# A graph network on one core: who zeroes two PSUM banks in each turn of phase 4

## The chip, the core and the metric

The kernel runs on one core of a Trainium2 chip. Its metric is the time of one execution in microseconds of the device, as the median of several runs. The core has five engines with their own instruction queues: TensorE (PE, matmuls; its weight loads are shown as PEld), VectorE (DVE), ScalarE (ACT), GpSimd (POOL) and SyncE (SP, which issues most transfers here). They wait for each other by semaphores. Matmuls write into PSUM, which has eight banks of 512 float32 columns; ACT and DVE can read and write it too.

## The reference, cut to what matters

There are 50000 nodes with 128 features and 50000 edges, sorted by their destination. Four graph layers follow each other, each on a layer norm and a relu of `x` and each added to `x`. The change lies in the third layer:

```python
def sage_conv(h, W_self, W_neigh, b):
    agg = segment_sum(h[src], dst, num_segments=N) / deg
    return h @ W_self + agg @ W_neigh + b
h = relu(sage_conv(x, W_self1, W_neigh1, b1))      # 128 -> 256
return sage_conv(h, W_self2, W_neigh2, b2)         # 256 -> 128
```

The kernel multiplies `h` by both second weights ahead of the second sum, so that one half of the product (`T1`) becomes the table from which the next phase gathers, and the other half (`T2`) the state to which its sums are added.

## The kernel before, in words

Nodes are held in 392 blocks of 128 rows, in the order of their in-degree, and four blocks make a group. A phase is a loop over 98 turns, one for each group, two in an iteration (`Fori`, parity `b`). There are six such phases, one for each sum over edges. In each turn an engine does one step of each of several stages, with lags: a part `(lag, do)` of `staggered` works on group `n - lag` in turn `n`, and the order of the list is the order of its instructions. All engines do this on their own, and semaphore counts hold them together.

The sum over edges is the *walk*, on TensorE (`walk`, lines 935 to 968). POOL gathers rows of a table into `M`, a ring of 32 tiles of 128 edges. A window is 8 steps, each one tile against one block: a matmul of the one-hot matrix `OH` (made by DVE) with a tile, accumulated (`start=False`) into one quarter of a PSUM bank. Banks 0 to 2 are a ring of groups whose sums are still growing. A window that moves on by one or two groups needs one or two banks that are zero at its start. The table `tab_p` holds for each window which two banks are to be zeroed ahead of it: those of the ring that become new, or else a spare bank (4 or 6, by the parity of the window), where the zeros do no harm as long as nobody needs what is in it. Banks 4 and 6 take the output of this phase, so the zeroing waits until that of the group five turns back has been copied out (`copied(4, 5)`: `s_t1` counts ACT's copies of `T1`, `s_t2` DVE's additions into `T2`). Zeroing is done by two matmuls of `zero_h` with `start=True` (line 956). Then TensorE waits for the one-hots (`oh_ready`) and the tiles (`tiles_ready`) and does the 8 steps (line 965), which the chip runs as 16 matmuls, as each one in float32 is two.

In the phase called 4 (the walk with `ph = 3`, the stage names with `d = 4`) a turn is:

- TensorE: walk of m; `out4` of m-4 (line 1002, 8 matmuls of 256 columns into banks 4 and 6); `turn_rows` of m-2 (line 883, four transposes into bank 3); `hidden4` of m-3 (lines 990 and 991, four matmuls of 512 columns into banks 5 and 7).
- ACT: `sums` of m (two copies of banks into the ring `AG`, counted in `ev_act`); `product` of m-4 (two copies of half of banks 4 and 6 into `T1`, counted in `s_t1`; it waits for the stores of the group two turns before, `st`); `turned` of m-2 (bank 3 into `HT`, `s_ht`); `hidden4` of m-3 (two relus of banks 5 and 7 into `H`, `s_hid`). All its plain copies have the line of the helper `copy`, 653.
- DVE: one-hots, `pre4` (`AG` scaled into `HO`, which TensorE transposes), the addition into `T2` (line 1361) and a bias into `XB` (line 1380).
- SP: stores of `T1` (four, line 401) and `T2` (line 410), loads of `XB` and `Z` (line 419).

A wait stands in the code as `need(engine, semaphore, value)`; `stand` is an instruction on which a wait can rest. The values of a table are read on an engine by `entries`, a load from SBUF into registers (line 283) on the engine's own sequencer.

Of the kernel before, what the change touches and what calls it, by code (L numbers as in the profile page):

```python
# [25 lines left out]
ds = bass.ds  # L26

P = 128
# [9 lines left out]
US = 8  # L38
STEPW = 2 * US
WINS = STEPS // US  # L40
# [11 lines left out]
W4 = Q4 * P  # L52
# [31 lines left out]
def staggered(eng, parts, chain=None, links=0):  # L84

    most = max(lag for lag, _ in parts)
    first = max(1, (most + 3) // 2)
    for n in range(2 * first):  # L90
        for lag, do in parts:
            if n >= lag:
                do(*divmod(n - lag, 2))
    with eng.Fori(first, TURNS) as i:
        if chain:
            chain.turn(i, 2 * links, first)
        for b in range(2):
            for lag, do in parts:
                back, parity = divmod(b - lag, 2)
                do(i + back, parity)  # L100
        if chain:
            chain.over(TURNS)
    for n in range(GROUPS, GROUPS + most):
        for lag, do in parts:
            if n - lag < GROUPS:
                do(*divmod(n - lag, 2))


def program(nc, a, out):
    with ExitStack() as ctx, ExitStack() as early:  # L110
# [6 lines left out]
        def sem(name):  # L117
            return ctx.enter_context(nc.semaphore(name))
# [29 lines left out]
        zero_h = sb("zero_h", [P, W4], F16)  # L148
# [3 lines left out]
        tab_p = sb("tab_p", [1, WINS, STEPW], I32)  # L152
# [70 lines left out]
        banks = ctx.enter_context(nc.psum_tensor("banks", [P, 8 * W4], F32))  # L223
        ps = [banks[:, k * W4:(k + 1) * W4] for k in range(8)]
# [14 lines left out]
        s_rel = sem("walk_ready"); s_wt = sem("weights_turned"); s_ezero = sem("message_tail_zeroed"); s_tq = sem("message_steps_stored"); s_steps = sem("message_steps_loaded")  # L239

        tiles_ready = sem("tiles_ready"); win_done = sem("windows_done"); oh_ready = sem("onehots_ready")
        ev_act = sem("sums_copied")
        chunk_in = [sem(f"chunk_gathered{k}") for k in range(RING // GC)]
        idx_own = sem("indices_copied")
        paced = sem("paced")
# [15 lines left out]
        def at(d, w):  # L261
            return GROUPS * sum(ONE[w][:d])
# [5 lines left out]
        def need(eng, s, value):  # L268

            if not isinstance(value, int) or value > 0:  # L270
                eng.wait_ge(s, value)

        def settled(eng, d):

            for what, sems in (("st", st), ("sv", sv), ("sh", sh)):
                for k in range(2):
                    need(eng, sems[k], turns(d + 1, what))

        why = "counts of edges and blocks bound every entry"

        def entries(eng, table, n, most):
            return [nc.s_assert_within(v, 0, most, skip_runtime_bounds_check_because=why) for v in
                    nc.values_load_multi_w_load_instructions(table, engines=[eng.engine], min_val=0, max_val=most,  # L283
                                                             skip_runtime_bounds_check_because=why)[1]]
# [23 lines left out]
        def stand(eng):  # L308

            eng.sem_inc(paced, 1)  # L310
# [340 lines left out]
        def _(act):  # L651
# [36 lines left out]
            def turned(d):  # L688

                def do(i, b):  # L690
                    g = 2 * i + b
                    act.wait_ge(s_tr, g + (at(d, "tr") + 1))
                    if d in (4, 6):
                        need(act, s_mma, g + (at(d, "mma") - 1))
                    elif d != 3:
                        need(act, s_mm, g + (at(d, "mm") - 1))
                    if d in (3, 5):
                        need(act, sh[b], turns(d, "sh", i))
                    stand(act)
                    copy(HT[:, b, :], pt).then_inc(s_ht, 1)  # L700
                return do

            def product(d):

                def do(i, b):
                    g = 2 * i + b
                    act.wait_ge(s_mm, g + (at(d, "mm") + 1))
                    need(act, st[b], turns(d, "st", i))
                    stand(act)
                    from_ = [q(ps[6 + b] if d == 0 else ps[4 + 2 * b])] if d < 2 else half_of(d, b, 0)  # L710
                    for part, bank in zip(parts_of(d, T1[:, b, :]), from_):
                        last = copy(part, bank)
                    last.then_inc(s_t1, 1)
                return do

            def sums(ph):

                def do(i, b):
                    w = 2 * i + b
                    spot = entries(act, tab_a[0:1, ds(w, 1), :].rearrange("o w k -> o (w k)"), 4, (AGR - 1) * W4)  # L720
                    spot[0:2] = [nc.s_assert_within(x, 0, 2 * W4, skip_runtime_bounds_check_because=why) for x in spot[0:2]]
                    act.wait_ge(win_done, w + (WINS * ph + 1))
                    need(act, s_pre, w + (at(ph + 1, "pre") - 2))
                    need(act, ev_act, w + WINS * ph)
                    stand(act)
                    copy(AG[:, ds(spot[2], W4)], banks[:, ds(spot[0], W4)])
                    copy(AG[:, ds(spot[3], W4)], banks[:, ds(spot[1], W4)]).then_inc(ev_act, 1)
                return do
# [27 lines left out]
            def hidden4(i, b):  # L756
# [4 lines left out]
                nc.scalar.activation(H[:, b, 0, :], ps[5], ACT.Relu, bias=b1col[:, 0:1])  # L761
                nc.scalar.activation(H[:, b, 1, :], ps[7], ACT.Relu, bias=b1col[:, 1:2]).then_inc(s_hid, 1)  # L762

            settled(act, 3)
            staggered(act, [(0, sums(3)), (4, product(4)), (2, turned(4)), (3, hidden4)])
            settled(act, 4)
            staggered(act, [(5, product(5)), (4, turned(5)), (3, normed(5, Z)), (0, sums(4)), (2, deviations(5, (s_pre, at(5, "pre"))))])

# [27 lines left out]
        def _(pe):  # L796
            mm = nc.tensor.matmul
# [24 lines left out]
            for k in range(Q4):  # L822
                last = mm(ps[2][0:BC, k:k + 1], deg[:, k * BC:(k + 1) * BC], ones[:, 0:1], start=True, stop=True)
            last.then_inc(s_cnt, 1)
            pe.wait_ge(s_deg, 3)
            for t, (k, src_) in enumerate(((6, deg), (7, dego))):
                for c in range(Q4):
                    last = nc.tensor.transpose(ps[k][0:BC, c * P:(c + 1) * P], src_[:, c * BC:(c + 1) * BC], ident[:, :])
# [3 lines left out]
            for c in range(Q4):  # L832
                last = mm(ps[3][0:BC, c * BC:(c + 1) * BC], ones[0:BC, 0:BC], diag[:, c, :], start=(c == 0), stop=False, skip_group_check=True)
# [8 lines left out]
            for k in range(2):  # L842
                for c in range(Q4):
                    last = mm(ps[4 + k][:, c * BC:(c + 1) * BC], ones[0:BC, :], diag[:, c, :],
                              start=(c == 0), stop=False, skip_group_check=True)
# [62 lines left out]
            for kind in range(3):  # L908
                w = TABW[kind]
# [25 lines left out]
            def walk(ph, unused=None):  # L935
                if ph == 5:
                    pe.wait_ge(s_steps, 16)
                need(pe, ev_act, WINS * ph)
                need(pe, s_t1, at(ph + 1, "t1"))
                need(pe, s_t2, at(ph + 1, "t2"))  # L940
                for k in range(3):
                    mm(ps[k], zero_h[:, 0:P], zero_h[:, :], start=True, stop=False, skip_group_check=True)

                def do(i, b):
                    w = 2 * i + b
                    v = nc.values_load_multi_w_load_instructions(
                        tab_p[0:1, ds(w, 1), :].rearrange("o w k -> o (w k)"), engines=[pe.engine], min_val=0, max_val=1 << 28,
                        skip_runtime_bounds_check_because=why)[1]
                    rows_at = [nc.s_assert_within(x, 0, (RING - 1) * P if ph < 5 else (US - 1) * P, skip_runtime_bounds_check_because=why) for x in v[0:8]]
                    sums_at = [nc.s_assert_within(x, 0, 11 * P, skip_runtime_bounds_check_because=why) for x in list(v[8:13]) + [x & 2047 for x in v[13:16]]]  # L950
                    fresh_at = [nc.s_assert_within(x >> 16, 0, 7 * W4, skip_runtime_bounds_check_because=why) for x in (v[14], v[13])]
                    need(pe, ev_act, w + WINS * ph)
                    if unused is not None:
                        unused(i, b)
                    for k in range(2):
                        mm(banks[:, ds(fresh_at[k], W4)], zero_h[:, 0:P], zero_h[:, :], start=True, stop=False, skip_group_check=True)  # L956
                    pe.wait_ge(oh_ready, w + (WINS * ph + 1))
                    if ph < 5:
                        pe.wait_ge(tiles_ready, ((v[15] >> 16) & 511) + (TILES * ph + 1))
                        source = M[:, :, :].rearrange("p t d -> p (t d)")  # L960
                    else:
                        pe.wait_ge(etl[b], i * 16 + 16)
                        source = M[:, (2 + b) * US:(3 + b) * US, :].rearrange("p t d -> p (t d)")
                    for k in range(US):
                        last = mm(banks[:, ds(sums_at[k], P)], OH[:, b * US + k, :], source[:, ds(rows_at[k], P)],  # L965
                                  start=False, stop=False, skip_group_check=True)
                    last.then_inc(win_done, 1)
                return do
# [475 lines left out]
```

## Time and profile before

| what | value |
|---|---|
| runs | 7191.38, 7150.73, 7104.94 us (median 7150.73) |
| the profiled execution | 7101.85 us |
| its span, first to last instruction | 7100.1 us |
| busy share of the span | PE 65%, PEld 47%, DVE 48%, ACT 43%, POOL 45% |
| mean granted clock of TensorE | 0.833 of 2.4 GHz |

The span is that of one execution that the profiler recorded. Shares are means over all stages, of which each has its own limit, so that they don't say what a change in one phase is worth. The phase in question begins near 3650 us and ends near 4680 us of the span. Rows for TensorE's matmuls have modelled ends, and the row of its weight load (PEld) is the better mark of when a step began.

### The profile page before, as it was taken

The page shows a single profiled execution, that of the slowest core. Times are in us where ns is not written, and L with a number is a line of the kernel's source. Part 1 is how long each engine was busy: PE and PEld are TensorE (multiplying, and loading weights), DVE is VectorE, ACT ScalarE, POOL GpSimd, SP SyncE. Part 2 cuts the span into 40 slices and gives each one's busy share as a digit, 9 for nine tenths or more (in the row PEclk, how much of TensorE's full clock was granted, in tenths as well). Part 3 has the DMA queues.
Part 4 walks back from the last instruction along what each step waited for, and adds up shares of the span by engine and source line. Part 5 has one row for each costly group of instructions (what it writes and reads, how often), then busy time and mean ns, then how long its engine had stood idle before and what let it go on. Part 6 is the DMA issues. An engine that isn't in the chain of part 4 may idle for free.

```text
span 7100.1 us, 136722 instructions
## 1 busy us (share of the span) xinstructions
PE 4647.1 (65%) x23129; PEld 3337.0 (47%) x23130; DVE 3440.3 (48%) x11290; ACT 3084.1 (43%) x6571; POOL 3212.0 (45%) x3244
## 2 busy tenths in 40 slices
PE   4555666466547776566549999967766156666657
PEld 1133333355435555454437777655555144444444
DVE  7864444333217765566533333236554235554546
ACT  7933333244325554354433333335444134454446
POOL 0024444445644456455642334434455555555551
PEclk9877777799878998787769999989888577787778
DMA  2212222133334444455534444446665344454444
GB/s 76 74 46 66 66 66 67 51 100 104 99 90 124 141 140 126 133 186 184 165 123 127 134 134 137 127 122 198 191 188 176 99 125 138 135 148 132 142 131 142
DMA packets 1061001, 879.24 MB, mean 124 GB/s; under 512 B 134328, under 2 KB 866000, under 8 KB 1060924
## 3 DMA queue, kind: packets, MB, share of 16 engines
q1 hardware_dynamic: 960572, 697.60, 32.2%
q0 software_dynamic: 100352, 180.83, 9.7%
q14 instruction: 56, 0.46, 0.0%
q8 instruction: 21, 0.34, 0.0%
HBM read 491.13 MB, written 412.40 MB: 127 GB/s over the span
## 4 chain that ended last, share of the span: by engine, by line
SPq 25%; issue 21%; PE 17%; another core or an unknown queue 11%; ACT 3%; DVE 3%; DMA 1%; ACTq 1%; DVEq 0%; POOL 0%; POOLq 0%
PE banks L1002 4%; PE banks L965 4%; SPq L401 4%; SPq L440 4%; SPq L467 3%; SPq L433 3%; SPq L410 2%; SPq L283 2%; PE banks L990 2%; PE banks L991 2%; SPq L310 1%; SPq L419 1%; PE banks L956 1%; PE banks L1015 1%
## 5 line engine op out<-in xcount | busy, mean ns | idle before, releaser
L564 POOL DMA_INDIRECT M<-table_a,six x1176 | 1212.5, 1031 | 1044.5 <-PE banks L965 569.4
L965 PE MATMUL banks<-M,OH 128*128 x9408 | 1436.6, 312 | 360.3 <-issue 244.3
L965 PEld LDWEIGHTS banks<-M,OH 128*128 128x128 f32 x9408 | 1345.8, 224 | 556.8 <-issue 532.5
L564 POOL DMA_INDIRECT M<-table_b,six x784 | 783.8, 1000 | 899.1 <-PE banks L965 622.4
L653 ACT ACTIVATE AG<-banks x1176 | 634.2, 591 | 1268.9 <-remote 878.9
L1311 DVE TENSOR_TENSOR OH<-lane,dstrel 128x1024 f32<-128x1024 f32 x588 | 720.5, 1226 | 784.3 <-remote 451.0
L956 PE MATMUL banks<-zero_h 128*128 128x512 f16 x1176 | 405.0, 430 | 773.3 <-ACT AG L653 447.0
L559 POOL DMA_INDIRECT edges_by_block<-pack,pos_i x392 | 377.7, 964 | 825.3 <-DVE pos_i L1184 705.8
L653 ACT ACTIVATE T<-banks 128x512 f32<-128x512 f32 (+1 forms) x588 | 297.6, 524 | 917.7 <-DMA table_b<-T 268.3
L564 POOL DMA_INDIRECT M<-table_pairs,six x392 | 399.8, 1020 | 515.1 <-DVE ES L1395 392.0
L883 PE MATMUL banks<-ident,HO 128*128 128x128 f32 x2352 | 421.8, 309 | 229.9 <-issue 107.4
L956 PEld LDWEIGHTS banks<-zero_h 128*128 128x128 f16 x1176 | 116.7, 99 | 951.7 <-issue 925.4
L653 ACT ACTIVATE HT<-banks 128x512 f32<-128x512 f32 x686 | 407.3, 594 | 175.0 <-remote 125.6
L883 PEld LDWEIGHTS banks<-ident,HO 128*128 128x128 f32 x2352 | 320.8, 160 | 307.6 <-issue 192.8
L564 POOL DMA_INDIRECT M<-table_pairs,dix x392 | 405.1, 1033 | 119.5 <-issue 114.6
L1177 DVE CUSTOM_DVE_ANT_0 junk<-banks,oh_bk 128x392 f32<-128x392 f32 x392 | 220.7, 563 | 358.9 <-remote 196.7
L1002 PE MATMUL banks<-w,H 128*128 128x256 f32 x1568 | 361.7, 384 | 19.7 <-ACT H L762 19.7
L898 PE MATMUL banks<-w,HT 128*128 128x128 f32 x1568 | 266.2, 324 | 151.5 <-ACT HT L653 110.9
L1323 DVE SCALAR_TENSOR_TENSOR Z<-AG,rdr,XB 128x128 f32<-128x128 f32 x784 | 223.9, 347 | 284.8 <-DMA state<-Z 233.1
L1407 DVE TENSOR_TENSOR Z<-banks,bu2bc 128x512 f32<-128x512 f32 x98 | 67.8, 691 | 596.0 <-remote 438.3
L1361 DVE TENSOR_TENSOR T<-banks,XB 128x256 f32<-128x256 f32 x196 | 74.1, 420 | 580.7 <-issue 316.0
L685 ACT ACTIVATE SD<-MV,epsc 128x4 f32<-128x4 f32 x392 | 116.6, 297 | 544.1 <-issue 303.0
(270 smaller groups left out, 8268.2 us busy)
## 6 DMA issues: line engine op xcount, KB each, us to landing
XB<-state SPq DMA_DIRECT2D x392, 256.0 KB
state<-T SPq DMA_DIRECT2D x196, 256.0 KB
table_a<-T SPq DMA_DIRECT2D x784, 64.0 KB
state<-Z SPq DMA_DIRECT2D x196, 256.0 KB
h_turned<-HT SPq DMA_DIRECT2D x196, 256.0 KB
table_pairs<-T SPq DMA_DIRECT2D x392, 128.0 KB
M<-messages SPq DMA_DIRECT2D x98, 512.0 KB
XB<-in_x SPq DMA_DIRECT2D x390, 128.0 KB
```

The lines of the kernel that those rows point to most:

```text
L401: sp.dma_start(table[ds(r, P), :], q(buf[:, b, :])[:, j, :]).then_inc(done[b], 16)
L440: sp.dma_start(q(x_rank[g])[:, j, :], a["x"][ds(r, P), :]).then_inc(sv[b], 16)
L559: nc.gpsimd.indirect_dma_start(out=edges, out_offset=bass.IndirectOffsetOnAxis(ap=pos_i[b][:, j:j + 1], axis=0), in_=pack[b][:, j, :], in_ ...
L564: nc.gpsimd.indirect_dma_start(out=M[:, slot, :], out_offset=None, in_=table, in_offset=bass.IndirectOffsetOnAxis(ap=idx, axis=0)).then_in ...
L653: return nc.scalar.activation(dst_, src_, ACT.Copy)
L883: last = nc.tensor.transpose(q(pt)[:, j, :], q(src_[:, b, :])[:, j, :], ident[:, :])
L898: last = mm(q(ps[6 + b] if d == 0 else ps[4 + 2 * b])[:, j, :], lhs, w, start=True, stop=True)
L956: mm(banks[:, ds(fresh_at[k], W4)], zero_h[:, 0:P], zero_h[:, :], start=True, stop=False, skip_group_check=True)
L965: last = mm(banks[:, ds(sums_at[k], P)], OH[:, b * US + k, :], source[:, ds(rows_at[k], P)], start=False, stop=False, skip_group_check=True)
L1002: last = mm(half, q(H[:, b, h, :])[:, j, :], w42[:, h, :, :].rearrange("p k d -> p (k d)"), start=(h == 0), stop=(h == 1))
L1311: v.tensor_tensor(OH[:, b * US:(b + 1) * US, :], lanes, ids, ALU.is_equal).then_inc(oh_ready, 1)
L1323: last = v.scalar_tensor_tensor(q(into)[:, j, :], q(sums_at)[:, j, :], col[:, ds(g * Q4 + j, 1)], other(j), ALU.mult, ALU.add)
```

## The change

In phase 4 alone (`ph == 3`) TensorE no longer does the two matmuls of zeros. A new stage of ACT, `zeroed4`, copies `zero_h` into the two banks that the table names, with the waits that TensorE had, and counts each copy in `s_zero`; the second copy waits for the first. TensorE waits for both ahead of the one-hots and the tiles. The three banks that are zeroed once ahead of the phase stay with TensorE, and `s_bank` tells ACT that they are done. ACT's list of stages is put into another order, and all but `zeroed4` come one turn later in the count of the loop: an iteration that zeroes for window n does `product` of n-5, `sums` of n-1, `turned` of n-3 and `hidden4` of n-4. The other phases are unchanged.

```diff
@@ -239,7 +239,7 @@
         s_rel = sem("walk_ready"); s_wt = sem("weights_turned"); s_ezero = sem("message_tail_zeroed"); s_tq = sem("message_steps_stored"); s_steps = sem("message_steps_loaded")
 
         tiles_ready = sem("tiles_ready"); win_done = sem("windows_done"); oh_ready = sem("onehots_ready")
-        ev_act = sem("sums_copied")
+        ev_act = sem("sums_copied"); s_zero = sem("banks_zeroed"); s_bank = sem("first_banks_zeroed")
         chunk_in = [sem(f"chunk_gathered{k}") for k in range(RING // GC)]
         idx_own = sem("indices_copied")
         paced = sem("paced")
@@ -761,8 +761,25 @@
                 nc.scalar.activation(H[:, b, 0, :], ps[5], ACT.Relu, bias=b1col[:, 0:1])
                 nc.scalar.activation(H[:, b, 1, :], ps[7], ACT.Relu, bias=b1col[:, 1:2]).then_inc(s_hid, 1)
 
+            def zeroed4(i, b):
+                w = 2 * i + b
+                fresh_at = [nc.s_assert_within(x >> 16, 0, 7 * W4, skip_runtime_bounds_check_because=why) for x in
+                            entries(act, tab_p[0:1, ds(w, 1), 2 * US - 3:2 * US - 1].rearrange("o w k -> o (w k)"), 2, 1 << 28)]
+                need(act, ev_act, w + WINS * 3)
+                if not isinstance(w, int) or w >= 5:
+                    need(act, s_t1, w + (at(4, "t1") - 4))
+                    stand(act)
+                    need(act, s_t2, w + (at(4, "t2") - 4))
+                stand(act)
+                copy(banks[:, ds(fresh_at[1], W4)], zero_h[:, :]).then_inc(s_zero, 1)
+                act.wait_ge(s_zero, 2 * w + 1)
+                stand(act)
+                copy(banks[:, ds(fresh_at[0], W4)], zero_h[:, :]).then_inc(s_zero, 1)
+
             settled(act, 3)
-            staggered(act, [(0, sums(3)), (4, product(4)), (2, turned(4)), (3, hidden4)])
+            act.wait_ge(win_done, WINS * 3)
+            act.wait_ge(s_bank, 1)
+            staggered(act, [(5, product(4)), (1, sums(3)), (0, zeroed4), (3, turned(4)), (4, hidden4)])
             settled(act, 4)
             staggered(act, [(5, product(5)), (4, turned(5)), (3, normed(5, Z)), (0, sums(4)), (2, deviations(5, (s_pre, at(5, "pre"))))])
 
@@ -939,7 +956,9 @@
                 need(pe, s_t1, at(ph + 1, "t1"))
                 need(pe, s_t2, at(ph + 1, "t2"))
                 for k in range(3):
-                    mm(ps[k], zero_h[:, 0:P], zero_h[:, :], start=True, stop=False, skip_group_check=True)
+                    last = mm(ps[k], zero_h[:, 0:P], zero_h[:, :], start=True, stop=False, skip_group_check=True)
+                if ph == 3:
+                    last.then_inc(s_bank, 1)
 
                 def do(i, b):
                     w = 2 * i + b
@@ -952,8 +971,11 @@
                     need(pe, ev_act, w + WINS * ph)
                     if unused is not None:
                         unused(i, b)
-                    for k in range(2):
-                        mm(banks[:, ds(fresh_at[k], W4)], zero_h[:, 0:P], zero_h[:, :], start=True, stop=False, skip_group_check=True)
+                    if ph == 3:
+                        pe.wait_ge(s_zero, 2 * w + 2)
+                    else:
+                        for k in range(2):
+                            mm(banks[:, ds(fresh_at[k], W4)], zero_h[:, 0:P], zero_h[:, :], start=True, stop=False, skip_group_check=True)
                     pe.wait_ge(oh_ready, w + (WINS * ph + 1))
                     if ph < 5:
                         pe.wait_ge(tiles_ready, ((v[15] >> 16) & 511) + (TILES * ph + 1))
```

## Rows read from the trace of the kernel before

**Rows 1.** Stretches of 20 us: busy time per engine, clock, DMA share, GB/s.

```profile
core 0: us, PE busy (x) PEld busy (x) DVE busy (x) ACT busy (x) POOL busy (x), PEclk, DMA share, GB/s
...
4200.00:4220.00 20.00, 20.00 (x100) 14.63 (x99) 7.30 (x11) 7.55 (x15) 7.56 (x8) 1.00 0.44 131
...
4460.00:4480.00 20.00, 17.20 (x84) 12.02 (x82) 6.46 (x10) 4.65 (x10) 10.75 (x12) 1.00 0.40 118
4480.00:4500.00 20.00, 18.40 (x74) 12.99 (x75) 4.63 (x8) 6.89 (x14) 7.56 (x8) 0.91 0.46 131
```

**Rows 2.** Chain of waits, 4200 to 4240 us: start, us, what.

```profile
by line: PE banks L1002 34.6%; PE banks L965 20.9%; PE banks L991 18.2%; PE banks L990 17.2%; PE banks L956 5.4%; PE banks L883 4.4%
...
4200.16 0.43 PE banks L956 x2
...
4202.38 3.46 PE banks L1002 x16
```

**Rows 3.** Timeline, two turns: start, us, engine, line, instruction [idle before, releaser].

```profile
4200.22 1.97 PEld L965 LDWEIGHTS banks<-M,OH 128*128 128x128 f32 x16
4200.36 0.69 ACT L761 ACTIVATE H<-banks,b1col 128x512 f32<-128x512 f32 x1 [2.71 <-PE banks L991]
...
4205.98 0.66 ACT L653 ACTIVATE T<-banks 128x256 f32<-128x256 f32 x2 [2.21 <-issue]
...
4209.76 1.97 PEld L965 LDWEIGHTS banks<-M,OH 128*128 128x128 f32 x16
...
4212.28 1.09 ACT L653 ACTIVATE AG<-banks  x2 [1.10 <-PE banks L965]
...
4215.59 0.66 ACT L653 ACTIVATE T<-banks 128x256 f32<-128x256 f32 x2 [2.22 <-issue]
...
4216.37 0.76 DVE L1361 TENSOR_TENSOR T<-banks,XB 128x256 f32<-128x256 f32 x2 [6.15 <-ACT T L653]
```

**Rows 4.** Line 965, 3710 to 4330 us: shortest, median, longest, first and last start.

```profile
L965 PEld LDWEIGHTS banks<-M,OH x1040: 190/192/192, 3713.5 to 4326.1; 128*128 128x128 f32 x174
```

**Rows 5.** Timeline: three walk starts, and rows of a stalled turn.

```profile
3713.47 1.97 PEld L965 LDWEIGHTS banks<-M,OH 128*128 128x128 f32 x16
...
4333.84 1.97 PEld L965 LDWEIGHTS banks<-M,OH 128*128 128x128 f32 x16
...
4341.63 0.66 ACT L653 ACTIVATE T<-banks 128x256 f32<-128x256 f32 x2 [4.24 <-remote]
...
4347.98 5.40 PE L1002 MATMUL banks<-w,H 128*128 128x256 f32 x16 [1.88 <-ACT H L762]
...
4630.04 1.97 PEld L965 LDWEIGHTS banks<-M,OH 128*128 128x128 f32 x16
```

**Rows 6.** Lines 283, 271, 653 on ACT's sequencer (ACTq): shortest, median, longest.

```profile
L283 ACTq TENSOR_LOAD <-tab_a x93: 304/308/619, 3713.6 to 4621.0; - x93
...
L271 ACTq ALU_OP  x273: 35/35/35, 3734.8 to 4626.6; - x137
...
L653 ACTq FUSED_REGOPS  x130: 55/55/60, 3715.8 to 4326.8; - x130
```

**Rows 7.** Timeline: an engine that goes on after a result.

```profile
4343.17 0.69 DVE L1380 TENSOR_TENSOR XB<-XB,sb2bc 128x512 f32<-128x512 f32 x1
...
4344.12 1.23 DVE L1311 TENSOR_TENSOR OH<-lane,dstrel 128x1024 f32<-128x1024 f32 x1 [0.26 <-issue]
...
4580.87 0.41 DVE L1361 TENSOR_TENSOR T<-banks,XB 128x256 f32<-128x256 f32 x1
...
4581.45 0.26 PEld L956 LDWEIGHTS banks<-zero_h 128*128 128x128 f16 x2 [1.87 <-issue]
...
4582.15 1.86 PEld L965 LDWEIGHTS banks<-M,OH 128*128 128x128 f32 x16 [0.43 <-issue]
```

**Rows 8.** ACT's groups by form, whole span: busy, mean ns of one, idle before.

```profile
L653 ACT ACTIVATE AG<-banks x1176 | 634.2, 591 | 1268.9 <-remote 878.9 <-PE banks L965 324.8 <-issue 50.5
...
L773 ACT ACTIVATE ES<-ES 128x512 f32<-128x512 f32 x98 | 61.7, 630 | 59.6 <-DVE ES L1395 37.4 <-issue 21.2
...
L743 ACT ACTIVATE nsr<-nsr 128x392 f32<-128x392 f32 x1 | 0.5, 512 | 0.0
```

## The prediction

> **What bounds the kernel now.** I first looked for the stretch that the change touches, and asked what sets its length: phase 4, a loop of 98 turns (392 blocks in groups of four). The table of 20 us slices shows TensorE at 20.00 of 20 us there, with the full clock of 2.4 GHz [rows 1]. The chain of waits says the same more sharply: through four turns nothing but TensorE's lines is on it, one matmul behind the other, and the two matmuls of zeros take 0.43 us of each turn [rows 2]. The timeline gives the period: the first weight load of line 965 comes at 4200.22 and at 4209.76, 9.54 us later [rows 3]. It holds from 3713.47 to 4333.84: 1040 loads of line 965 lie in that stretch, 16 a turn, so 65 turns, and 620.37 / 65 = 9.544 [rows 4, 5]. From 4333.84 to the last walk at 4630.04 there are 28 more turns in 296.2 us; 28 x 9.544 would be 267.2, so some 29 us are stalls, and going through the timeline turn by turn I found them in nine turns. In one of them ACT's copy of `T` waited 4.24 us instead of 2.21, and no engine released it [rows 3, 5]; by the code it can only have been the landing of the stores of two turns before. So TensorE sets the pace, except in those nine turns.
>
> I measure everything below from the first weight load of line 965 of a turn, m.
>
> **What is removed.** Two matmuls of zeros, 0.43 us a turn, all on the path. If nothing else ended later, a turn would be 9.544 - 0.43 = 9.12 us. Over 93 turns that is 40 us: the most that the change can give, 0.6% of the run.
>
> **What is added and moved.** ACT now does, in each turn: `product` of m-4 (the two copies of `T`), `sums` of m (the two copies of `AG`), the two zeroings for turn m+1, `turned` of m-2 (`HT`), `hidden4` of m-3 (`H`). Before, `sums` came ahead of `product`. ACT has idle time for two more copies. What matters is the order, because the next walk now waits for the second zeroing, and the first zeroing needs `sums` of m and `product` of m-4, which itself needs `out4` of m-4, the 3.4 us of matmuls right behind walk m. I followed this chain through one turn:
>
> 1. `T` starts 5.76 (4205.98 after 4200.22) or 5.83 (4215.59 after 4209.76) into the turn, when `out4` is done; its pair takes 0.66. Mean end: 6.45 [rows 3].
> 2. `sums` can no longer run at 2.5 (4212.28), under `out4`; it stands behind `product` [rows 3]. Its registers have to be loaded first. The load is 0.308 us on ACT's own sequencer; with a register operation for an address (0.055) and the three waits that `sums` has (0.035 each, as line 271's) some 0.5 us [rows 6]. This runs while the copies of `T` are under way, so what shows is less. From below: -0.1, as instructions of ACT overlap (two `AG` of 0.591 take 1.09 together [rows 3, 8]); from above: 0.5. I take 0.2, since the load can start only once the copies of `T` are handed over. The `AG` pair is 1.09. End: 7.74.
> 3. The first zeroing waits for ACT's own `AG` result and then for two more counts, with a step after each. The nearest rows: DVE went on 0.26 after the end of its own result (4344.12 after 4343.17 + 0.69), and TensorE's weight load came 0.17 after the end of DVE's addition (4581.45 after 4580.87 + 0.41) [rows 7]. With two more waits and steps I take 0.42, between 0.17 and 0.5. Start: 8.16. The other two counts are then long there: DVE's addition ended at 7.37 (4216.37 + 0.76) [rows 3].
> 4. A copy of zeros, 512 wide, from SBUF to PSUM, is not in the trace. The nearest are the copies out of PSUM, 591 ns; from SBUF to SBUF, 392 wide, 512 ns, and 512 wide with a function 630 ns [rows 8]. I take 0.60, between 0.51 and 0.63. End: 8.76.
> 5. The second zeroing waits for the first (both may fall on the same spare bank). One wait on its own result: 0.22, between 0.17 and 0.5. Then 0.60 again. End: 9.58.
> 6. TensorE wakes 0.17 after, as at 4581.45, and then goes through its waits for `oh_ready` and `tiles_ready`. Before, they ran far ahead of the array. Where TensorE had really waited they show: 0.43 us of "issue" ahead of the first load of line 965 at 4582.15 [rows 7]. I take 0.53 for both, as part of the second runs under the first, between 0.43 and 0.7.
>
> Sum: 10.11 us from one walk to the next. TensorE is done with turn m at 9.12 and would now stand for a microsecond. The turn grows by 10.11 - 9.54 = 0.57 us, in place of shrinking by 0.43. All low ends together give 9.2 (just above TensorE's own 9.12), all high ends 11.1; both need every term to err the same way.
>
> **What the destination may be worth.** The Trainium skill, "ScalarE: Activation LUTs", section "Step-by-step: what each stage is for", says that ScalarE reaches PSUM sooner than SBUF as a destination. No row here shows it; by it the two zeroings would be nearer their low end, and a turn shorter by up to 0.18 us, a run of 7182.
>
> **What else moves, and what hides it.** `HT` and `H` come behind the zeroings: `HT` some 0.5 after the second zeroing starts (8.98), at 9.5 instead of right behind `T`; its reader, `hidden4` of the next turn, comes 5.8 us into that turn, so it has over 5 us. `H` would run from 10.0 to 11.3 (two of 0.69, overlapping [rows 3]); `out4` needs it when the 1.9 us of walk m+1 are over, at 12.0, so 0.7 us of cover is left. If that cover were gone, `out4` would slip by the excess, and with it the whole chain. SP's queue is not reordered: it stores `T` and loads `XB` and `Z` on the counts of `product`, DVE's addition and `hidden4`, and those fall at the same point of a turn as before; the stores of `T` get half a microsecond more to land before their buffer is needed. DVE's preparation reads sums that are a turn old. POOL's gathers wait for walks, which come later, not closer. Ahead of the turn at 3713.47 the walks wait for gathered tiles, and the zeroings lie under that; only one of those turns follows its `AG` pair directly, and there I add 2 us.
>
> **The sum.** 84 undisturbed turns x 0.57 = 48 us. The nine disturbed turns end by a transfer, not by TensorE; I add nothing for them, and take off 4 us because the longer turns give the transfers time. With the 2 us at the start: +46 us. The profiled execution lasted 7101.85 us (span 7100.1), which makes 7148; the median of the three runs is 7150.73, 49 us above it, so that the forecast on that scale is 7197. A measurement of this kernel can tell about 1% (72 us) from no change; the three runs lie 1.2% apart.
>
> **Rivals.**
> - *ACT keeps up.* If the pauses and zeroings are all at their low ends, the turn falls to TensorE's 9.12 and the run to 7111. For it: ACT is idle for more than half of each turn. Against it: that idle time lies under `out4`, before `T` can start. Chance 0.06.
> - *The chain is shorter, and transfers give some back.* A turn of 9.5 to 9.8, or disturbed turns that lose most of their 29 us, since every transfer has more time. Run: 7135 to 7170. Chance 0.17.
> - *The forecast*, a turn of 9.8 to 10.5: 7170 to 7225, 7197 likeliest. Chance 0.57.
> - *Slower by more than 1%.* TensorE now stands a microsecond each turn; the mechanism would be its clock. A drop has a price in the trace: after a stall, the matmuls of line 1002 took 5.40 us from start to end in place of 3.6 (3.46 from one line to the next [rows 2]), 1.8 us more: they ran in part at 1.2 GHz, after TensorE had idled for 1.88 us [rows 5]. It decides from about every fifth turn on: 17 drops make 31 us on top of 46, and that is over 1%. For it: the slice from 4480, where TensorE idled for 1.6 us, has a mean clock of 0.91 [rows 1]. Against it: the slice from 4460, with TensorE busy for 17.20 of 20 us, less than the 90% that I expect, has 1.00. A drop in every second of 84 turns would give 7197 + 76 = 7273. Together with pauses at their high ends: 7225 to 7300, chance 0.17. The Trainium skill, "TensorE: Matmul & The Clock Gate", Part 1, has the rule behind it: the clock is held at half unless activity releases it, so that idle time is paid a second time. The row from 4460 speaks against its biting at this much idle time.
> - *Nothing changes*, as the zeroings fall where something else was late anyway: the chain of [rows 2], which holds TensorE alone, leaves little room. Chance 0.03.
>
> The range of 8 in 10 takes the forecast's own case, most of the short chain and the lower part of the slow case: 7140 to 7245. A gain of over 1% is beyond the 40 us that could be had, but for the spread of the runs: 0.03. Slower by over 1% (above 7222) takes the slow case and the top of the forecast's: 0.21. Within 1%: 0.76.
>
> **What would show it.** In the profile after: the first loads of line 965 some 10.1 us apart where they were 9.544; TensorE busy 18 of 20 us; `AG` starting a little behind `T`, at 6.6; the zeroings as rows of `banks<-zero_h` on ACT of about 0.6 us, starting at 8.2 and 9.0; an idle time of 1 us ahead of line 965 that ACT ends; the clock still 1.00. If the period is 9.12 the pauses of steps 2, 3, 5 and 6 are wrong; if it is above 10.5 with the clock below 1.00, the fourth case holds. The forecast is wrong as a whole if TensorE's idle time is ended by something else than the zeroings, by `H` for one.

## The result and the profile after

The changed kernel took 7237.27 us, median of 10 runs (7199.75 to 7272.74), beside 7155.04 for the kernel before: a ratio of 1.0108, 95% interval 1.0074 to 1.0143. A second timing gave 7225.53 us (8 runs) beside 7157.99 (12 runs; a thirteenth, a slow one of 8529.21 us, is left out) and 1.0096, 1.0065 to 1.0128. So it is about 1% slower, 82 us by the medians of the first timing and 68 by those of the second, where I had forecast 46. The profiled execution lasted 7184.74 us (span 7183.0), beside 7101.85 before.

The 20 us slices, which answer to [rows 1], show where TensorE no longer works through:

```profile
core 0: us, PE busy (x) PEld busy (x) DVE busy (x) ACT busy (x) POOL busy (x), PEclk, DMA share, GB/s
4200.00:4220.00 20.00, 18.64 (x90) 13.20 (x89) 6.36 (x10) 9.23 (x18) 3.58 (x5) 1.00 0.36 110
...
4460.00:4480.00 20.00, 13.77 (x59) 8.72 (x57) 6.29 (x10) 8.21 (x17) 10.23 (x11) 0.97 0.44 129
4480.00:4500.00 20.00, 19.23 (x84) 15.03 (x85) 3.98 (x9) 6.99 (x15) 7.25 (x8) 0.86 0.33 101
```

In the first slice TensorE is busy 18.64 of 20 us where it was 20.00, ACT has gone from 7.55 to 9.23, and the clock is full. The chain of waits from 4200 to 4240, which held TensorE alone in [rows 2], is now mixed:

```profile
by line: issue 47.9%; PE banks L1024 22.9%; PE banks L987 15.4%; DVE OH L1333 6.4%; DVE T L1383 4.6%; ACT banks L653 3.1%; DVE XB L1402 3.0%; ACTq L283 3.0%; DVE HO L1398 1.7%; ACT T L653 1.3%; DVEq L94 0.8%; ACTq L271 0.6%; DVEq L1333 0.5%
...
4205.61 2.05 PE banks L987 x16
4207.65 3.49 PE banks L1024 x16
```

`hidden4` and the four transposes have left it, and nearly half is "issue", time for which the profile names no releaser. It does not name the bound by itself; the timeline does. It answers to [rows 3]: line 965 is now 987, line 1002 is 1024. The columns are start, us, engine, line, instruction and the idle time before it.

```profile
4174.82 1.86 PEld L987 LDWEIGHTS banks<-M,OH 128*128 128x128 f32 x16 [1.61 <-issue]
...
4180.57 0.66 ACT L653 ACTIVATE T<-banks 128x256 f32<-128x256 f32 x2 [4.65 <-issue]
...
4181.37 1.09 ACT L653 ACTIVATE AG<-banks  x2
...
4182.89 0.60 ACT L653 ACTIVATE banks<-zero_h 128x512 f16 x1 [0.44 <-issue]
...
4183.72 0.60 ACT L653 ACTIVATE banks<-zero_h 128x512 f16 x1 [0.23 <-ACT banks L653]
...
4184.85 1.86 PEld L987 LDWEIGHTS banks<-M,OH 128*128 128x128 f32 x16 [1.45 <-issue]
...
4185.31 0.69 ACT L762 ACTIVATE H<-banks,b1col 128x512 f32<-128x512 f32 x1
...
4186.67 3.32 PEld L1024 LDWEIGHTS banks<-w,H 128*128 128x128 f32 x16
...
4193.55 0.60 ACT L653 ACTIVATE banks<-zero_h 128x512 f16 x1 [0.97 <-issue]
...
4195.51 1.86 PEld L987 LDWEIGHTS banks<-M,OH 128*128 128x128 f32 x16 [2.08 <-issue]
```

The turn from 4174.82 to 4184.85 takes 10.03 us. Measured from its start, `T` comes at 5.75, `AG` at 6.55, the zeroings at 8.07 and 8.90, the next walk at 10.03: 0.53 after the second zeroing ends. It alternates with turns of about 10.15; the mean of the ordinary ones is 10.09. The next turn is one of the odd ones: `T` and `AG` come on time, but the pause ahead of the first zeroing is 0.97 instead of 0.44, and the turn takes 10.66.

The length of the phase as a whole can be read from one row, the loads of `out4`, with shortest, median and longest duration and the first and last start. First the kernel before, then the changed one:

```profile
L1002 PEld LDWEIGHTS banks<-w,H x1568: 186/190/337, 3715.4 to 4670.9; 128*128 128x128 f32 x196
```

```profile
L1024 PEld LDWEIGHTS banks<-w,H x1568: 186/190/338, 3730.1 to 4758.3; 128*128 128x128 f32 x196
```

The phase was 955.5 us long and is 1028.2, 72.7 more. In this pair of executions the part ahead of it is 14.7 longer as well and the part behind it 4.5 shorter; neither holds a changed instruction but for the start of the phase, and in the other executions below, on other chips too, the part ahead came out anywhere from 3656 to 3763. So the change is to be sought in the 72.7.

### The profile page after: what moved, and what is told of

Same layout as the page of the kernel before. It is cut to its first block, busy times and chain, and to the rows that moved or that the text cites. A ratio compares the mean times of both kernels' runs of the same rounds, so it can differ in the third digit from the quotient of the medians.

```text
span 7183.0 us, 137445 instructions
## 1 busy us (share of the span) xinstructions
PE 4666.1 (65%) x22933; PEld 3340.7 (47%) x22934; DVE 3435.7 (48%) x11290; ACT 3191.9 (44%) x6767; POOL 3203.5 (45%) x3244
## 4 chain that ended last, share of the span: by engine, by line
issue 25%; SPq 23%; PE 12%; another core or an unknown queue 10%; ACT 5%; DVE 4%; ACTq 2%; DMA 1%; DVEq 1%; POOL 0%; POOLq 0%
SPq L440 4%; PE banks L987 3%; SPq L467 3%; SPq L401 3%; PE banks L1024 3%; SPq L433 3%; SPq L410 2%; SPq L283 2%; SPq L310 1%; SPq L419 1%; PE banks L1037 1%; ACTq L283 1%; ACT AG L653 1%; DVE ST L1092 1%
## 5 line engine op out<-in xcount | busy, mean ns | idle before, releaser
L987 PE MATMUL banks<-M,OH 128*128 x9408 | 1473.0, 317 | 488.0 <-issue 278.7
L987 PEld LDWEIGHTS banks<-M,OH 128*128 128x128 f32 x9408 | 1365.9, 228 | 749.1 <-issue 738.8
L978 PE MATMUL banks<-zero_h 128*128 128x512 f16 x980 | 350.5, 445 | 728.3 <-ACT AG L653 414.2
L978 PEld LDWEIGHTS banks<-zero_h 128*128 128x128 f16 x980 | 97.8, 100 | 852.9 <-issue 826.1
L674 ACT ACTIVATE HO<-Z,BI,SC 128x128 f32<-128x128 f32 x784 | 321.9, 484 | 57.1 <-DVE BI L1290 22.5
```

The costliest lines, as they stand in the source:

```text
L674: last = nc.scalar.activation(q(HO[:, b, :])[:, j, :], cell, ACT.Relu, bias=BI[:, b, j:j + 1], scale=SC[:, b, j:j + 1])
```

## Experiments

For each look, the length of phase 4 from that same row; the mean of the ordinary turns in its first two thirds, from the starts of `out4` in the timeline; what is left of the difference to the first look at before when 93 times the difference of the turns is taken off; and the time that slow steps took on ACT's own sequencer (register operations and semaphore steps of 0.54 to 0.74 us, which usually take 0.02 to 0.07), counted one by one in the trace.

| look | phase 4, us | ordinary turn | left over | slow ACT steps, us |
|---|---|---|---|---|
| before | 955.5 | 9.54 | | 0 |
| before, second look | 953.5 | 9.54 | -2 | 0 |
| changed | 1028.2 | 10.09 | +22 | 24.5 |
| changed, second look | 1008.3 | 10.09 | +2 | 11.7 |
| changed, third look | 1026.4 | 10.09 | +20 | 22.5 |
| order alone | 956.2 | 9.54 | +1 | 0 |
| sums first | 943.0 | 9.48 | -7 | 0.7 |
| third zeroing | 1095.2 | 10.81 | +22 | 21.8 |
| spare in the ring | 940.0 | 9.28 | +9 | 0 |
| product first, free spare | 984.0 | 9.88 | -3 | 8.3 |
| one each | 925.7 | 9.33 | -10 | 0 |
| half of H | 924.0 | 9.11 | +9 | 0 |

The theory was that of the prediction: the walk stands behind ACT's chain `out4`, `T`, `AG`, two zeroings. Its rivals were that the order of ACT's stages costs by itself, that the wait for the addition of `T` costs, or TensorE's clock.

**Order alone.** TensorE keeps the zeros; only the order on ACT is that of the changed kernel.

```
-staggered(act, [(0, sums(3)), (4, product(4)), (2, turned(4)), (3, hidden4)])
+staggered(act, [(4, product(4)), (0, sums(3)), (2, turned(4)), (3, hidden4)])
```

> The kernel before, in which ACT does its product ahead of its sums as in the changed one, while TensorE still zeroes by matmuls. By the chain theory AG ends at 7.8 us of the turn, ahead of the zero matmuls at 8.9, so that the turn stays at 9.54. The rival that the new order costs something whoever zeroes gives a turn above 9.7.

It took 7141.85 us (one run; before 7155.6). The turn is 9.54 and the phase 956.2. Moving `sums` behind `product` costs nothing while TensorE zeroes and no copy of ACT's stands between the sums and the walk.

**Sums first.** The changed kernel with its two first stages exchanged.

```
-staggered(act, [(5, product(4)), (1, sums(3)), (0, zeroed4), (3, turned(4)), (4, hidden4)])
+staggered(act, [(1, sums(3)), (5, product(4)), (0, zeroed4), (3, turned(4)), (4, hidden4)])
```

> The changed kernel with one thing undone: ACT copies the sums before the products again, and zeroes behind both. The first theory (a turn is as long as the chain out4, T, AG, zeroing, zeroing, walk) takes AG out of that chain: the first zeroing then waits for DVE's addition, which ends 7.4 us into the turn; 7.4 + 0.2 + 0.6 + 0.23 + 0.6 + 0.5 gives a turn of 9.5 to 9.6 us in place of 10.1, and a run within 0.3% of the kernel before. The rival that ACT's added instructions themselves, or TensorE's waiting as such, cost the time leaves the turn at 10.0 or more and the run 1% slower, since the instructions are the same.

7134.37 us (10 runs), ratio 0.9987 (0.9961 to 1.0013): the loss is gone, and no gain is shown. Its timeline:

```profile
4183.21 1.86 PEld L987 LDWEIGHTS banks<-M,OH 128*128 128x128 f32 x16 [0.89 <-issue]
...
4185.62 1.09 ACT L653 ACTIVATE AG<-banks  x2 [1.01 <-PE banks L987]
...
4188.94 0.66 ACT L653 ACTIVATE T<-banks 128x256 f32<-128x256 f32 x2 [2.23 <-PE banks L1024]
...
4190.72 0.60 ACT L653 ACTIVATE banks<-zero_h 128x512 f16 x1 [1.12 <-DVE T L1383]
...
4191.55 0.60 ACT L653 ACTIVATE banks<-zero_h 128x512 f16 x1 [0.23 <-ACT banks L653]
...
4192.68 1.86 PEld L987 LDWEIGHTS banks<-M,OH 128*128 128x128 f32 x16 [0.90 <-issue]
```

`AG` is back under `out4`. ACT still waits 1.12 us, now for DVE's addition of `T`, and TensorE still stands ahead of the walk; the turn is 9.47, just under the 9.54 of before. So of the 0.97 us that the changed turn lies above TensorE's own 9.12, some 0.6 are the place of `sums`, and the rest is the chain through `T`.

**Third zeroing.** One of the two banks is zeroed twice, so that ACT makes three copies a turn.

```
-act.wait_ge(s_zero, 2 * w + 1)
+act.wait_ge(s_zero, 3 * w + 1)
...
+copy(banks[:, ds(fresh_at[1], W4)], zero_h[:, :]).then_inc(s_zero, 1)
+act.wait_ge(s_zero, 3 * w + 2)
...
-pe.wait_ge(s_zero, 2 * w + 2)
+pe.wait_ge(s_zero, 3 * w + 3)
```

> The changed kernel with a third copy of zeros by ACT in each turn, into the bank of the first, with its own wait. If the zeroings lie in series on the path, as the chain theory says, a turn grows by one copy and one pause, 0.60 + 0.23 = 0.83 us, to 10.9, and phase 4 by some 75 us. If something else sets the turn (TensorE's clock, transfers), it grows by less than half of that.

7272.18 us (one run; before 7155.6). The turn goes to 10.81 and the phase from 1028.2 to 1095.2: a zeroing more costs 0.72 us a turn, where I had expected 0.83. The rows say why it is less: the added copy goes to the bank of the one before it, needs no register step for an address, and starts 0.12 after it, not 0.23.

```profile
4173.88 1.32 ACT L653 ACTIVATE banks<-zero_h 128x512 f16 x2 [0.45 <-ACT AG L653]
4175.43 0.60 ACT L653 ACTIVATE banks<-zero_h 128x512 f16 x1 [0.23 <-ACT banks L653]
```

The length of ACT's chain is what the walk stands behind.

**Spare in the ring.** A zeroing that no sum needs goes to a spare bank. Here the spare is a bank of the ring of sums that is free at that time, so that the zeroings wait neither for `T` nor for its addition, and ACT makes them right behind `sums`.

```
-link(v.memset(by_two(spare[:, :])[:, :, 1], 6.0))
+link(v.tensor_copy(spare[:, :], g3_f[:, 2, :]))
...
-    need(act, s_t1, w + (at(4, "t1") - 4))
...
-    need(act, s_t2, w + (at(4, "t2") - 4))
...
-staggered(act, [(5, product(4)), (1, sums(3)), (0, zeroed4), ...
+staggered(act, [(1, sums(3)), (0, zeroed4), (5, product(4)), ...
```

> The changed kernel with the zeroings taken out of the chain: the spare bank of the table is the one of the ring of three that is free in any case, so that a zeroing needs neither the product nor the addition, and ACT does sums, zeroings, product in this order. By the chain theory the sums start at 2.5 us of a turn under out4, the zeroings are over at 5.5, and the turn is TensorE's own work, 9.12 us in place of 9.54 before and 10.1 after: 40 us less than the kernel before, ratio 0.993 to 0.997. The rival that zeroing on ACT costs as such (instructions, a shared port to PSUM) leaves the turn above 9.5.

7134.55 us (12 runs), ratio 0.9985 (0.9959 to 1.0011): no gain is shown, and the expected ratio was missed. The turn is 9.28, not 9.12. The timeline shows what is late instead:

```profile
4188.02 1.95 PE L983 MATMUL banks<-M,OH 128*128 x16
...
4188.38 0.69 ACT L761 ACTIVATE H<-banks,b1col 128x512 f32<-128x512 f32 x1 [2.72 <-PE banks L1009]
...
4188.97 0.68 ACT L762 ACTIVATE H<-banks,b1col 128x512 f32<-128x512 f32 x1
...
4189.86 3.32 PEld L1020 LDWEIGHTS banks<-w,H 128*128 128x128 f32 x16
```

`H` starts when the last matmuls of `hidden4` are done and ends at 4189.65; `out4` loads its first weights 0.21 later. Before, the 0.43 us of zeros and the 1.8 us of the walk lay over it; now the walk alone does, and by the turn it is too short by 0.16 (9.28 less 9.12).

**Half of H.** The same kernel, but the first matmul of `out4` waits for the first half of `H` alone and the second for both.

```
-nc.scalar.activation(H[:, b, 0, :], ps[5], ACT.Relu, bias=b1col[:, 0:1])
+nc.scalar.activation(H[:, b, 0, :], ps[5], ACT.Relu, bias=b1col[:, 0:1]).then_inc(s_h0, 1)
...
-pe.wait_ge(s_hid, g + (at(4, "hid") + 1))
+pe.wait_ge(s_h0, g + 1)
...
+                        if (j, h) == (0, 1):
+                            pe.wait_ge(s_hid, g + (at(4, "hid") + 1))
```

> The free spare bank with the sums first (a turn of 9.28 with all zeroings on ACT and none on the path), and the first matmul of out4 now waits for the first half of H alone, the second matmul for both. If the 0.16 us that the turn of 9.28 lies above TensorE's own 9.12 are the end of H, which the walk alone no longer covers, the turn is 9.12, phase 4 some 38 us shorter than before, the ratio 0.994 to 0.996. If they are something else (writes of ACT and TensorE into PSUM at once, weight loads), the turn stays at 9.28 and the ratio at that of the free spare bank, 0.9985.

6966.72 us (12 runs) beside 6999.49 on that chip, ratio 0.9963 (0.9942 to 0.9984): faster than the kernel before, the only one here with all zeroings on ACT that is, though a little less than expected. The turn is 9.11. The rows of `H` and of the loads of `out4`:

```profile
4183.48 0.69 ACT L761 ACTIVATE H<-banks,b1col 128x512 f32<-128x512 f32 x1 [2.44 <-PE banks L1009]
...
4184.06 0.68 ACT L762 ACTIVATE H<-banks,b1col 128x512 f32<-128x512 f32 x1
...
4184.79 3.33 PEld L1022 LDWEIGHTS banks<-w,H 128*128 128x128 f32 x16
```

The loads start 0.05 after the second half of `H` ends (4184.74), where with the wait for both they started 0.21 after it: they follow the walk now, and no longer `H`. So the 0.16 were `H`, and the 9.12 that I had put as TensorE's own is measured.

**Product first, free spare.** The changed kernel's order, with the spare of the ring; the edit is shown against the run with that spare.

```
-staggered(act, [(1, sums(3)), (0, zeroed4), (5, product(4)), (3, turned(4)), (4, hidden4)])
+staggered(act, [(5, product(4)), (1, sums(3)), (0, zeroed4), (3, turned(4)), (4, hidden4)])
```

> The changed kernel's order on ACT (product, sums, zeroings), but the spare bank is a bank that no reader of phase 4 needs, so that the zeroings no longer wait for the addition of T. If the length of ACT's chain, with sums standing behind product, sets the turn, the turn falls from 10.1 only by the two waits and steps that step 3 of the prediction counts behind the count of the sums, about 0.2 us: 9.9 us, a phase some 60 us longer than before. If instead the wait for the addition was what the walk stood behind, the turn falls to 9.3 as it does with the sums first.

7012.99 us (one run; before 6999.49 on that chip). The turn is 9.88, as the first theory had it, and not 9.3; the pause ahead of the first zeroing falls from 0.44 to 0.23. The phase is 28.5 us longer than in the first look at before, on another chip; the 60 of the expectation was my sum gone wrong (93 x 0.34 = 32). So the two waits and steps behind the count of `sums` cost 0.21, and the order costs 0.60 (9.88 against 9.28 with the same spare, where `H` and no longer ACT's zeroings ends the turn).

**One each.** Sums first; ACT zeroes one bank, TensorE makes one matmul of zeros. By my edit both fall on the same bank, and the second new bank of a turn is not zeroed, so that sums come out wrong; the number of instructions is that meant, and the run stands for their time alone.

```
-act.wait_ge(s_zero, 2 * w + 1)
...
-copy(banks[:, ds(fresh_at[0], W4)], zero_h[:, :]).then_inc(s_zero, 1)
...
-pe.wait_ge(s_zero, 2 * w + 2)
+pe.wait_ge(s_zero, w + 1)
+mm(banks[:, ds(fresh_at[0], W4)], zero_h[:, 0:P], zero_h[:, :], start=True, stop=False, ...)
```

> Sums first, and the work is shared: ACT zeroes one bank of a turn, TensorE the other by one matmul. ACT's chain ends more than half a microsecond ahead of TensorE, so TensorE sets the turn: 9.544 less one matmul of zeros (0.21) is 9.33 us, some 20 us off phase 4, a ratio of 0.997. If ACT's copy still stood on the path, the turn would be 9.5, a ratio of 0.999.

6985.25 us (10 runs), ratio 0.9971 (0.9944 to 0.9999), a turn of 9.33: TensorE's 9.54 less one matmul of zeros, half of the 0.43 of both.

**Second and third looks.**

> The changed kernel once more, for a second look at what lies above its turn of 10.1. If the disturbed turns are a property of its order (any delay of T reaches the next walk, and ACT's sequencer stands on that path), phase 4 again has 40 to 55 us above its ordinary turns, and the lone turns of 10.6 come back about once in nine, with sequencer instructions of 0.5 to 0.7 us on ACT. If they were an accident of one execution, some 29 us as in the kernel before, and no such turns.

> The changed kernel timed once more and looked at a third time. If its turn of 10.1 in place of 9.54 is all that lasts (93 x 0.57 = 53 us), and the disturbed turns only scatter (51 us above the ordinary turns in the first look, 31 in the second, 29 before), the ratio is 1.007 to 1.009. If the disturbed turns are longer in the changed kernel as a rule, it is 1.010 to 1.014 again and the third look has 40 us or more above the ordinary turns.

> The kernel before once more, for a second look at its own disturbed turns. One theory: what lies above the ordinary turns of phase 4 is set by late transfers and slow sequencer steps that vary from one execution to the next; then the 29 us of the first look come back as anything from 20 to 40 us, at a turn of 9.54. The other: they belong to the order of the work, and come back as 28 to 30 us in the same turns.

The changed kernel's turn is 10.09 in all three looks. What lies above it is not: 22, 2 and 20 us left over. Lone turns of some 10.6 came eleven times in the first look, but three and seven times in the others, not once in nine. The second look was on a chip on which the kernel before ran 2% faster, and no look at before was made there. The third and the second look at before were taken on one chip, one after the other: 1026.4 against 953.5, and 51 of those 73 are the turn. Before came back within 2 us of its first look, with its long turns for the most part at the same places. So the disturbed turns are as a rule longer in the changed kernel, but by an amount that varies.

## Why the prediction came out short

**The chain, steps 1 to 6, held.** (The high ends of its terms add up to 11.0, not 11.1.) Forecast: `T` at 5.79, `AG` ending at 7.74, zeroings at 8.16 and 8.98, walk at 10.11. Measured in the turn at 4174.82: 5.75, 7.64, 8.07, 8.90, 10.03, and 10.09 as a mean. The price that no row of before showed, a copy of zeros into PSUM, came out at the value taken:

```profile
L653 ACT ACTIVATE banks<-zero_h x196: 601/601/602, 3666.2 to 4716.5; 128x512 f16 x196
```

The Trainium skill, "ScalarE: Activation LUTs", section "Step-by-step: what each stage is for", says that ScalarE reaches PSUM sooner than SBUF. The turn was not shorter by the 0.18 that I had worked out from it. The rows don't settle it: 601 ns stand beside 591 for the copies out of PSUM into SBUF, and beside 630 for one from SBUF to SBUF that computes a function as well [rows 8], so that no pair differs in the destination alone. The cover for `H` held too: it ended 11.18 into the turn and `out4` came at 11.85.

**What failed is the term for the disturbed turns.** I had put them at nothing, less 4 us, because they "end by a transfer, not by TensorE". First, they contain the longer chain as well: 93 turns x 0.55 make 51 us, not 84 x 0.57. Second, some 20 us more came on top in two of three looks: in the first, 51 and 22 make the 73 by which the phase grew.

Nor do they end by a transfer. In the stall that I had shown, at 4341.63, I took `T` to wait for the landing of stores. The trace has the times at which the counts change: the last landing of those stores came at 4328.82, the count of `out4` at 4341.50. In two larger stalls it is the same: 4531.20 and 4547.47 for the `T` at 4547.66 before, 4663.01 and 4680.12 for the `T` at 4680.31 after. ACT's sequencer says so too. By the code it waits first for `out4`, then reckons the value for the stores (line 271) and waits for them (line 310). Both steps come only just ahead of `T`; here they are in the stall after, from 4671 to 4680.3:

```profile
L271 ACTq FUSED_REGOPS  x1: 43/43/43, 4680.1 to 4680.1; - x1
```

```profile
L310 ACTq EVENT_SEMAPHORE  x1: 17/17/17, 4680.2 to 4680.2; - x1
```

So it is TensorE's count that comes late: in the two larger stalls over 5 us after the end of the last row of `out4`. Its counts for the transposes and `hidden4` follow within 0.15 us, though their rows end well apart. What held them is not shown. Turns in which `T` starts over 1.5 us behind the last row of `out4` make a good part of what is left over: four in the first look at the changed kernel (24 us above ordinary turns), two in the second (11) and three in the third (20), beside two (8) and one (3) in the looks at before. It is not the whole of it, as product first with the free spare had three too (17 us), and -3 left over.

What such a stall costs can be read from two of them. Before:

```profile
4538.44 3.62 PE L1002 MATMUL banks<-w,H 128*128 128x256 f32 x16
...
4547.66 0.66 ACT L653 ACTIVATE T<-banks 128x256 f32<-128x256 f32 x2 [5.98 <-remote]
...
4549.37 0.90 PE L956 MATMUL banks<-zero_h 128*128 128x512 f16 x2 [3.44 <-DVE T L1361]
4550.04 3.23 PEld L965 LDWEIGHTS banks<-M,OH 128*128 128x128 f32 x16 [0.42 <-issue]
...
4553.30 3.62 PE L1002 MATMUL banks<-w,H 128*128 128x256 f32 x16
```

After:

```profile
4671.35 3.62 PE L1024 MATMUL banks<-w,H 128*128 128x256 f32 x16
...
4680.31 0.66 ACT L653 ACTIVATE T<-banks 128x256 f32<-128x256 f32 x2 [9.76 <-remote]
...
4681.22 1.08 ACT L653 ACTIVATE AG<-banks  x2 [0.24 <-issue]
...
4684.70 3.49 PEld L987 LDWEIGHTS banks<-M,OH 128*128 128x128 f32 x16 [6.69 <-issue]
4684.71 3.78 PE L987 MATMUL banks<-M,OH 128*128 x16 [5.87 <-ACT banks L653]
...
4688.28 4.64 PE L1024 MATMUL banks<-w,H 128*128 128x256 f32 x16
```

Before, the walk came 2.38 us after a late `T` (4550.04 less 4547.66), while in an ordinary turn it came 3.78 after (4209.76 less 4205.98 [rows 3]): a delay of `T` had 1.40 us of slack. After, it comes 4.39 behind a late `T` and 4.28 behind an ordinary one: no slack at all. `T` was late by about as much in both (5.60 and 5.34 behind the end of the row of `out4`), but TensorE stands 5.87 instead of 3.44 us, and more of what follows runs at 1.2 GHz: `out4` takes 4.64 instead of 3.62.

A second reason is ACT's sequencer, on which slow steps lie in the way of the new chain. Line 310, on ACT's sequencer in phase 4, in the changed kernel and then with the sums first:

```profile
L310 ACTq EVENT_SEMAPHORE  x652: 3/17/727, 3728.7 to 4717.1; - x163
```

```profile
L310 ACTq EVENT_SEMAPHORE  x651: 17/17/122, 3739.9 to 4641.6; - x163
```

The step that usually takes 17 ns took up to 727. In the odd turn above one such step, 0.68 us long, lies between `AG` and the first zeroing, and the turn is half a microsecond longer; eleven such lone turns make 6 us in that look. The table shows slow steps on ACT, but for a single one, only where `product` comes first and the zeroings are on ACT, and among these the looks with 22 to 25 us of them are those with 20 to 22 left over. That is a coincidence of numbers: in the lone turns the delay can be read from the rows, in the stalls they may be a companion. No run took them away alone.

**The rivals.** That ACT keeps up fell: 9.12 needs `sums` first, the free spare and half of `H`. That the chain would be shorter, and that nothing would change, fell with the turn of 10.09. The slower case came true in its size, by over 1% in the first timing and just under in the second, and not by its mechanism. That the measured time still lies in the range of 7140 to 7245 is in part luck: the range reached so high for the sake of this case, the clock. With TensorE standing a microsecond in each turn the clock stayed at 1.00 (18.64 of 20 us busy); it fell seven times, each time at idle times of 1.95 to 5.87 us, one of them just ahead of the slice from 4480 (0.86). The Trainium skill, "TensorE: Matmul & The Clock Gate", Part 1, says that the clock is held back by default and that activity releases it. The trace agrees as far as the clock fell at the stall of 5.87 us. With the third zeroing, where TensorE stands 1.35 us in an ordinary turn, the clock is 1.00 there too, but it fell in five turns with 1.87 to 1.98 us of it, so that part of that run's 22 us is the clock.

## What to carry to other kernels

Idle time of an engine is worth nothing where it lies ahead of what the work waits for: ACT was idle for more than half of a turn, but its zeroings stood behind `T`; the same two copies right behind `sums` cost nothing (a turn of 9.11 once `H` no longer ended it). When work is taken from the bound engine, ask what that work covered: here it hid 0.16 us of `H`, and of the kernels with all zeroings on ACT only the one that split that wait as well beat the kernel before. And price stalls apart from ordinary turns, and look up which count ended them: an edit that takes the slack out of a chain passes on in full the delay that the slack had taken up.

## What the runs showed of the hardware

A copy of 512 zeros into PSUM takes 0.60 us on ACT, and a copy that waits for the one before it starts 0.23 after its end, or 0.12 where it needs no new address. Register and semaphore steps of a sequencer, usually 0.02 to 0.07 us, at times take 0.54 to 0.74, and often several in a row on more than one engine. In the kernel before they fall mostly on SP and none on ACT; in the changed one on both. What causes them stays open. TensorE's counts can come some 5 us after its rows end, three stages' at once (4680.12, 4680.18 and 4680.27 in the stall shown); that stays open too.
